# A gated scan inside an eight-core macaron block: levels in two VectorE operations, more filler matmuls, orders made anew

## The chip, the cores and the metric

The kernel runs on the 8 cores of one Trainium2 chip. Each pair of cores works on one of four sequences: both do the whole sequence's early layers, and each ends with its own half of the rows. There is no exchange between cores. The metric is the device time in microseconds of the slowest core. Of one execution there is a hardware profile of every core.

## What is computed

The input `x` is (4, 512, 128). The reference, cut to its outline:

```python
x = x + 0.5 * L0_ffn(layernorm(x))   # MoE, 8 experts of width 176, top 2, silu(gate) * up
x = x + L0_attn(layernorm(x))        # gated linear attention: a scan over the 512 rows
x = x + 0.5 * L0_ffn(layernorm(x))
x = x + 0.5 * L1_ffn(layernorm(x))   # MoE, 8 experts of width 512, top 2
x = x + L1_attn(...)                 # spiking attention, 16 heads
x = x + 0.5 * L1_ffn(layernorm(x))
```

and the scan in `L0_attn`, one head of width 128:

```python
def step(S, inp):
    qt, kt, vt, gt = inp                      # k = 1 - sigmoid(lg), g = log_sigmoid(lg)
    S = jnp.exp(gt)[..., None] * S + kt[..., None] * vt[..., None, :]
    return S, jnp.einsum('bhd,bhde->bhe', qt, S)
```

## The kernel before

**Chunks and calls.** A sequence of 512 rows is held as two chunks of 256 (`c` = 0, 1), turned so that features lie on the partitions. A MoE layer on a chunk is a call: `up0.i`, `spread0.i`, `down0.i`, `end0.i` with i = 0 to 3 for the first kind (calls 0 and 1 ahead of the scan, 2 and 3 behind it), `up1.j`, `down1.j`, `sum1.j` with j = 0 to 2 for the second. Each product in fp32 quality is three matmuls of high and low parts; the low parts come from a subtraction on VectorE or GpSimd (`h_lo` at L1107 and L1205, weights at L1275 and L1295). `norm.n` are the layer norms (n = 2, 3 ahead of the two scan chunks, 4, 5 behind them), `route.r` the routers: logits, best two, places, gates; `turn.0` prepares projection weights.

**The scan without a loop.** The 256 rows of a chunk are two blocks of 128. Inside a block the scores come from seven levels, h = 1, 2, 4, ... 64: at level h, pairs of half-blocks of h rows are joined. Four rows of the chunk's buffer `gw` matter: `gq`, `gk`, `gF` (the decay from a half-block's start) and `gR` (the decay to its end). At each level VectorE makes the even half-blocks of X from `gk * gR` (the k side, L768) and the odd ones from `gq * gF` (the q side, L776), and then takes `gR` of the even (L779) and `gF` of the odd half-blocks (L783) on by the neighbour's last column. TensorE multiplies X with itself, and VectorE copies the wanted part of the scores through a mask (`score`, L836). Level 0 needs less. After the levels come "decayed k" (L787) and "decayed q" (L791), the state (`kv`, L797, L803), the output, its gate (L809), its norm (L814) and the sum into `x` (L823). The scan of chunk 1 starts from the state of chunk 0.

**Orders.** Every engine runs a list of steps written out in the file, `TENSOR_ORDER`, `SCALAR_ORDER`, `VECTOR_ORDER`, `GPSIMD_ORDER`; `scan.1:5-8` are steps 5 to 8 of chunk 1's scan. The lists interleave the end of call 1, the scans and the start of call 2. Semaphores alone decide when a step may run. The steps of the scan on TensorE are q, forget, v, gate in, level 0, gate, levels 1 to 3, self, levels 4 to 6, turn k, kv, o, turn o, out (0 to 17).

**Fillers.** `keep_busy` issues matmuls on a tile of zeros whose result nobody reads. `idle.0` are nine groups of 5 in the scan, each of which waits for a named VectorE step; `idle.5` are twelve groups of 3 at the start that wait for nothing; others stand in the spikes' attention:

```python
IDLE_START, IDLE_NEXT, IDLE_STEP, IDLE_EARLY = 20, 3, 5, 12
IDLE = [[(0, "k side 5"), (0, "decayed q"), (0, "gated"), (0, "add"), (1, "q side 0"), (1, "k side 2"), (1, "k side 4"),
         (1, "k side 5"), (1, "k side 6")],
```

**Weights.** The second kind's weights come in 16 pieces through a ring of four; `split1.0` on ScalarE (L1287) rounds a piece, `split1.0` on GpSimd (L1295) makes its low part in two halves (32 steps).

Of the kernel before, what the change touches and what calls it, by code (L numbers as in the profile page):

```python
# [129 lines left out]
SCAN_STEPS_V = ["q side 0", "decay q 0", *[f"{what} {n}" for n in range(1, LV)  # L130
                                           for what in ("k side", "q side", "decay k", "decay q")],
# [26 lines left out]
def in_order(text):  # L158
# [13 lines left out]
    idle.5:0-1 norm.0:0 norm.1:0 idle.5:2-3 route.0:0 up0.0:0-3 route.1:0 route.0:1 up0.0:4 idle.5:4-5 spread0.0:0  # L172
    idle.5:6 up0.0:5 spread0.0:1 up0.0:6 idle.5:7 spread0.0:2 idle.5:8-10 up0.0:7-8 down0.0:0 spread0.0:3 up0.0:9
    spread0.0:4 up0.0:10 down0.0:1-2 spread0.0:5 up0.1:0-1 down0.0:3-5 up0.1:2 end0.0:0 route.1:1 idle.5:11 up0.1:3
    turn.0:0 spread0.1:0 up0.1:4 turn.0:1 up0.1:5-6 norm.2:0 spread0.1:1 up0.1:7-8 spread0.1:2 down0.1:0 scan.0:0-1
    up0.1:9 spread0.1:3 scan.0:2 up0.1:10 scan.0:3 spread0.1:4 scan.0:4 down0.1:1 scan.0:5-6 down0.1:2 spread0.1:5
    scan.0:7 down0.1:3-5 scan.0:8-9 end0.1:0 scan.0:10-13 idle.0:0 norm.3:0 scan.0:14 scan.1:0-1 scan.0:15 scan.1:2-3
    scan.0:16 scan.1:4-7 idle.0:1-2 scan.0:17 scan.1:8-10 idle.0:3-5 norm.4:0 scan.1:11 idle.0:6 scan.1:12-13
    route.2:0 up0.2:0 scan.1:14 up0.2:1 scan.1:15 up0.2:2 route.2:1 up0.2:3 scan.1:16 up0.2:4 idle.0:7-8 spread0.2:0
    scan.1:17 up0.2:5-6 spread0.2:1 up0.2:7-8 spread0.2:2 norm.5:0 up0.2:9-10 route.3:0 spread0.2:3 down0.2:0  # L180
    up0.3:0-1 down0.2:1 spread0.2:4 down0.2:2 up0.3:2 spread0.2:5 up0.3:3 route.3:1 down0.2:3 up0.3:4 spread0.3:0
    up0.3:5 down0.2:4 spread0.3:1 down0.2:5 up0.3:6 end0.2:0 spread0.3:2 up0.3:7 down0.3:0 up0.3:8-9 spread0.3:3
    up0.3:10 norm.6:0 down0.3:1 spread0.3:4 up1.0:0-1 spread0.3:5 down0.3:2-5 up1.0:2 end0.3:0 route.4:0 up1.0:3-4
    down1.0:0 up1.0:5 down1.0:1 up1.0:6-7 down1.0:2 norm.7:0 up1.0:8 down1.0:3 sum1.0:0 route.5:0 down1.0:4
    up1.0:9-10 down1.0:5 sum1.0:1 down1.0:6-7 sum1.0:2 up1.0:11-12 down1.0:8 up1.0:13 down1.0:9 sum1.0:3 down1.0:10
    up1.0:14 down1.0:11 up1.0:15 down1.0:12 up1.1:0 sum1.0:4 down1.0:13 up1.1:1 sum1.0:5 down1.0:14 up1.1:2-3
    sum1.0:6 down1.0:15 down1.1:0 up1.1:4 sum1.0:7 down1.1:1-2 norm.8:0 up1.1:5-6 sum1.1:0 fire.0:0 up1.1:7 fire.0:1
    down1.1:3 up1.1:8 down1.1:4 up1.1:9 down1.1:5-6 sum1.1:1 up1.1:10-11 down1.1:7 up1.1:12 sum1.1:2 down1.1:8-9
    up1.1:13-14 sum1.1:3 down1.1:10-12 sum1.1:4 up1.1:15 sum1.1:5 down1.1:13 sum1.1:6 down1.1:14-15 sum1.1:7 norm.9:0
    fire.1:0-1 idle.1:0-1 idle.2:0-4 look.0:0-4 idle.3:0-4 idle.4:0-1 norm.10:0 idle.4:2 up1.2:0-1 route.6:0  # L190
    up1.2:2-3 down1.2:0 up1.2:4-5 down1.2:1-2 up1.2:6-7 down1.2:3-4 up1.2:8 sum1.2:0 down1.2:5 up1.2:9-10 sum1.2:1
# [1319 lines left out]
```

## Time and profile before

| | us |
|---|---|
| median of 3 runs | 210.83 |
| lowest and highest | 210.76, 211.0 |
| profiled execution, whole | 211.37 |
| its span, core 0 (slowest) | 209.6 |
| its spans, all cores | 205.9 to 209.6 |
| TensorE busy (matmuls) | 194.7 (93%) |
| VectorE busy | 167.5 (80%) |
| ScalarE, GpSimd busy | 108.2, 100.5 |

Busy time is that of the page of core 0. A matmul's end is modelled, and matmuls overlap, so TensorE can be "busy" and still wait a little before each one. The bracket behind an instruction, if there is one, is the idle time of its engine before it and what ended it. A row marked xN merges N instructions.

### The profile page before, as it was taken

How to read it: one execution, taken by the hardware profiler on the slowest of the kernel's cores; microseconds unless marked ns; L12 is line 12 of the kernel's file. 1: busy time of each engine (PE TensorE's matmuls, PEld its weight loads, DVE VectorE, ACT ScalarE, POOL GpSimd, SP SyncE). 2: the span in 40 equal slices, each digit the busy share in tenths (PEclk: the TensorE clock that was granted, in tenths of full speed). 3: DMA queues.
4: the chain of work that ended last, by engine and by line, in shares of the span. 5: the costliest groups of instructions: out<-in, count | busy, mean ns of one | idle time of the engine just before them, and what ended most of it. 6: DMA issues, size and time to landing. Idle time of an engine off the chain costs nothing.

```text
span 209.6 us, 4437 instructions; the slowest of 8 cores (205.9 to 209.6 us)
## 1 busy us (share of the span) xinstructions
PE 194.7 (93%) x1536; PEld 181.4 (87%) x1536; DVE 167.5 (80%) x520; ACT 108.2 (52%) x267; POOL 100.5 (48%) x108
## 2 busy tenths in 40 slices
PE   7979999997899999999999999999985859999992
PEld 5879998896699898999999999999974647999991
DVE  3778878799859899988769989899887856389872
ACT  2387767751351283765578566665641000477460
POOL 7308898951511108999765553353461202044520
PEclk9999999999769999999999999999999975999998
DMA  5999231210020003030000000000000000000000
GB/s 125 250 315 327 73 103 62 90 55 0 2 100 3 0 0 72 33 100 3 0 0 5 0 5 0 0 3 0 0 0 2 3 0 0 3 2 3 0 2 25
DMA packets 5240, 9.25 MB, mean 44 GB/s; under 512 B 698, under 2 KB 1850, under 8 KB 5218
## 3 DMA queue, kind: packets, MB, share of 16 engines
q1 hardware_dynamic: 4930, 8.87, 14.2%
q8 instruction: 12, 0.20, 0.4%
q10 hardware_dynamic: 288, 0.10, 0.2%
q14 instruction: 10, 0.08, 0.1%
HBM read 8.84 MB, written 0.13 MB: 43 GB/s over the span
## 4 chain that ended last, share of the span: by engine, by line
PE 65%; DVE 8%; issue 2%; POOL 1%; ACT 0%; DVEq 0%; ACTq 0%
PE bank L399 60%; PE bank L1240 3%; PE bank L515 1%; POOL arstd L864 1%; DVE x L1252 1%; DVE astats L881 1%; DVE gw L875 1%; DVE scores_sum L836 1%; DVE spk L900 1%; DVE stats L482 1%; DVE gw L768 1%; DVE x_own L1252 0%; ACT y_buf L1230 0%; DVE gw L776 0%; DVE gw L779 0%
## 5 line engine op out<-in xcount | busy, mean ns | idle before, releaser
L399 PE MATMUL bank<-xT_hi,w_hi 128*128 128x256 f32 x184 | 54.7, 297 | 1.3 <-DVE hid L1059 1.1
L399 PE MATMUL bank<-xT_lo,w_hi 128*128 128x256 f32 x184 | 51.9, 282 | 0.0
L399 PE MATMUL bank<-xT_hi,w_lo 128*128 128x256 f32 x184 | 51.6, 280 | 0.0
L1183 ACT ACTIVATE hid<-bank,cols 128x256 f32<-128x256 f32 x96 | 38.9, 474 | 20.0 <-PE bank L399 19.2
L1205 POOL TENSOR_TENSOR h_lo<-hid,h_hi 128x512 fp32r<-128x512 f32 x21 | 28.0, 1335 | 39.9 <-DVE h_hi L1195 39.9
L399 PE MATMUL bank<-h_hi,w_hi 128*128 128x256 f32 x140 | 41.6, 297 | 1.7 <-POOL h_lo L1107 1.7
L399 PE MATMUL bank<-h_lo,w_hi 128*128 128x256 f32 x140 | 39.5, 282 | 0.0
L399 PE MATMUL bank<-h_hi,w_lo 128*128 128x256 f32 x140 | 39.3, 281 | 0.0
L399 PEld LDWEIGHTS bank<-xT_hi,w_hi 128*128 128x128 f32 x184 | 34.7, 189 | 3.2 <-issue 1.8
L399 PEld LDWEIGHTS bank<-xT_hi,w_lo 128*128 128x128 f32 x184 | 34.7, 189 | 0.2 <-issue 0.2
L399 PEld LDWEIGHTS bank<-xT_lo,w_hi 128*128 128x128 f32 x184 | 34.6, 188 | 0.1
L1195 DVE CAST h_hi<-hid 128x512 fp32r<-128x512 f32 x48 | 25.2, 533 | 7.3 <-PE bank L399 4.2
L399 PE MATMUL bank<-idle_rows 128*128 128x256 bf16 x179 | 27.8, 314 | 1.9 <-POOL idle_rows L1447 1.1
L399 PEld LDWEIGHTS bank<-h_hi,w_hi 128*128 128x128 f32 x140 | 26.4, 188 | 2.4 <-POOL h_lo L1107 1.6
L1107 POOL TENSOR_TENSOR h_lo<-h_buf,h_hi 128x512 fp32r<-128x512 f32 (+1 forms) x21 | 25.3, 1211 | 6.4 <-ACT h_hi L1098 6.2
L399 PEld LDWEIGHTS bank<-h_hi,w_lo 128*128 128x128 f32 x140 | 26.4, 189 | 0.0
L399 PEld LDWEIGHTS bank<-h_lo,w_hi 128*128 128x128 f32 x140 | 26.4, 188 | 0.0
L399 PEld LDWEIGHTS bank<-idle_rows 128*128 128x128 bf16 x179 | 19.2, 113 | 7.1 <-POOL idle_rows L1447 1.1
L1295 POOL TENSOR_TENSOR w_lo<-raw,w_hi 128x256 fp32r<-128x256 f32 x32 | 23.7, 760 | 2.0 <-ACT w_hi L1287 2.0
L1053 ACT ACTIVATE s_buf<-bank 128x256 f32<-128x256 f32 x44 | 16.4, 380 | 14.0 <-PE bank L399 13.9
L1205 DVE TENSOR_TENSOR h_lo<-hid,h_hi 128x512 fp32r<-128x512 f32 x27 | 20.7, 767 | 0.5
L1059 DVE TENSOR_TENSOR hid<-bank,s_buf 128x256 f32<-128x256 f32 x44 | 18.0, 417 | 2.8 <-ACT s_buf L1053 2.4
(173 smaller groups left out, 345.3 us busy)
## 6 DMA issues: line engine op xcount, KB each, us to landing
raw<-in_w SPq DMA_DIRECT2D x16, 256.0 KB, 2.8
rows<-in_rows SPq DMA_DIRECT2D x1, 772.5 KB, 11.5
gw<-in_w SPq DMA_DIRECT2D x3, 256.0 KB, 6.4
gw<-in_w SPq DMA_DIRECT2D x1, 512.0 KB, 8.2
gw<-in_w SPq DMA_DIRECT2D x1, 448.0 KB, 9.8
gw<-in_w SPq DMA_DIRECT2D x1, 384.0 KB, 7.4
gw<-in_wt SPq DMA_DIRECT2D x1, 320.0 KB, 10.6
x<-in_x SPq DMA_DIRECT2D x2, 128.0 KB, 2.6
```

Source lines behind the costliest of these rows:

```text
L399: return nc.tensor.matmul(dst, lhsT, rhs, start=start, stop=stop)
L482: nc.vector.bn_stats(stats[:, c, t, :], src[:, t, :]).then_inc(done, 1)
L515: last = nc.tensor.transpose(side(c)[:, cut(t)], rows_[t], ident)
L768: nc.vector.tensor_tensor(xe, ke, re, ALU.mult).then_inc(v, 1)
L1053: nc.scalar.activation(s_buf[:, n % 2, :], half_of(UP[n % 2], 0), ACT.Silu).then_inc(f_silu, 1)
L1059: nc.vector.tensor_tensor(half_of(hid[:, G % 4, :], t % 2), half_of(UP[n % 2], 1), s_buf[:, n % 2, :], ALU.mult).then_inc(f_hp, 1)
L1107: engine.tensor_tensor(h_lo[:, G % RING, 0:w], h_buf[:, G % 2, 0:w], h_hi[:, G % RING, 0:w].bitcast(F32), ALU.subtract).then_inc(done, 1)
L1183: nc.scalar.activation(half_of(hid[:, G % 4, :], k), half_of(UP[G % 2], k), ACT.Silu, bias=cols[:, t:t + 1]).then_inc(m_silu, 1)
L1195: nc.vector.tensor_copy(h_hi[:, G % RING, :], hid[:, G % 4, :]).then_inc(m_hi, 1)
L1205: engine.tensor_tensor(h_lo[:, G % RING, :], hid[:, G % 4, :], h_hi[:, G % RING, :].bitcast(F32), ALU.subtract).then_inc(done, 1)
L1240: last = nc.tensor.transpose(half_of(SPREAD, 0)[:, cut(t)], y_buf[:, X % 2, cut(t)], ident)
L1295: nc.gpsimd.tensor_tensor(flat(w1_lo, low, low + w), raw1[:, k % W1_RING, part * w * P:(part + 1) * w * P], flat(w1_hi, low, low + w).bitc ...
```

## The change

- **Levels in two operations.** For levels 1 to 6 one VectorE operation, `sides`, writes both sides: its inputs and its output run over alternating blocks, from `gk` and `gR` for the even half-blocks and from `gq` and `gF` for the odd ones. A second one, `decays`, takes both decays on. To that end the rows are put in the order gk, gq, gR, gF in `gw`, and level 0 has only "q side 0" and "decay 0". The 33 VectorE steps of a scan become 21.
- **Fillers.** `idle.6`: ten groups of 3 matmuls that wait for nothing (the first waits for call 1's `h_buf`, which is long done there), among the products of both scans. Five stand ahead of `norm.4:0` and five between it and `spread0.2:0`.
- **Orders.** All four lists are new. Among the moves: on VectorE `up0.1:10` stands behind scan steps 0 to 3 (levels 0 and 1) where it stood behind 0 to 8, and `down0.1:5` ahead of level 2; `turn.0:0` and `route.1:1` on TensorE move ahead of call 1; `centre` on GpSimd goes to the front; GpSimd's `split1.0:14-21` stand between `norm.4:0` and `scan.1:0`.

```diff
-SCAN_STEPS_V = ["q side 0", "decay q 0", *[f"{what} {n}" for n in range(1, LV)
-                                           for what in ("k side", "q side", "decay k", "decay q")],
+SCAN_STEPS_V = ["q side 0", "decay 0", *[f"{what} {n}" for n in range(1, LV) for what in ("sides", "decays")],
...
-IDLE_START, IDLE_NEXT, IDLE_STEP, IDLE_EARLY = 20, 3, 5, 12
-IDLE = [[(0, "k side 5"), (0, "decayed q"), (0, "gated"), (0, "add"), (1, "q side 0"), (1, "k side 2"), (1, "k side 4"),
-         (1, "k side 5"), (1, "k side 6")],
+IDLE_START, IDLE_NEXT, IDLE_STEP, IDLE_EARLY, IDLE_FREE = 20, 3, 5, 12, 10
+IDLE = [[(0, "sides 5"), (0, "decayed q"), (0, "gated"), (0, "add"), (1, "q side 0"), (1, "sides 2"), (1, "sides 4"),
+         (1, "sides 5"), (1, "sides 6")],
...
-            rows_ = [gw[:, c, n, :] for n in range(11)]
+            rows_ = [gw[:, c, n, :] for n in (1, 3, 2, 0, 4, 5, 6, 7, 8, 9, 10)]
...
+        def alternating(two_rows, h):
+
+            partitions, (row, _), _ = two_rows.ap
+            return bass.AP(two_rows.tensor, two_rows.offset, [partitions, [2 * h, W // (2 * h)], [row + h, 2], [1, h]])
+
+        def last_of_other(row, h):
+
+            partitions, _ = row.ap
+            return bass.AP(row.tensor, row.offset + 2 * h - 1, [partitions, [2 * h, W // (2 * h)], [-h, 2], [0, h]])
...
+            elif what == "sides":
+
                 h = LEVELS[lv]
...
+                if lv == 1:
+                    dve.wait_ge(s, SCAN_S["decay"])
+                    dve.wait_ge(v, V["decay 0"])
                 else:
-
-                    dve.wait_ge(v, V[f"decay k {lv}" if lv else "q side 0"])
-                    nc.vector.tensor_tensor(fo, fo, last_of(fe, h), ALU.mult).then_inc(v, 1)
+                    dve.wait_ge(v, V[f"decays {lv - 1}"])
+                    dve.wait_ge(pt, SCAN_T.index(f"level {lv - 2}") + 1)
+                nc.vector.tensor_tensor([gX0, gX1][lv % 2].rearrange("p (s two h) -> p s two h", two=2, h=h),
+                                        alternating(gw[:, c, 0:2, :], h), alternating(gw[:, c, 2:4, :], h),
+                                        ALU.mult).then_inc(v, 1)
+            elif what == "decays":
+
+                h = LEVELS[lv]
+                both = alternating(gw[:, c, 2:4, :], h)
+                nc.vector.tensor_tensor(both, both, last_of_other(gF, h), ALU.mult).then_inc(v, 1)
...
+            if i == 6:
+                if k == 0:
+                    pe.wait_ge(f_h, 2 * G0)
+                keep_busy(SPREAD, IDLE_NEXT)
+                return
```

The scan in the new order on TensorE and VectorE:

```
TENSOR  ... scan.0:5-7 down0.1:4-5 scan.0:8-9 end0.1:0 scan.0:10 idle.0:0 idle.6:0 scan.0:11-12 norm.3:0 scan.0:13 idle.0:1
        scan.1:0-1 scan.0:14 scan.1:2-3 scan.0:15 scan.1:4-5 idle.6:1 scan.0:16 idle.0:2 idle.6:2 scan.0:17 scan.1:6-7
        idle.0:3 idle.6:3 idle.0:4 scan.1:8-10 idle.6:4 idle.0:5 norm.4:0 scan.1:11-12 route.2:0 scan.1:13 up0.2:0
        idle.6:5 scan.1:14 idle.0:6 up0.2:1-2 scan.1:15 up0.2:3 idle.6:6 scan.1:16 idle.0:7 up0.2:4 scan.1:17 route.2:1
        idle.6:7 up0.2:5 idle.0:8 idle.6:8-9 spread0.2:0 ...
VECTOR  ... scan.0:0-1 up0.1:9 down0.1:4 scan.0:2-3 up0.1:10 score.0:0 down0.1:5 scan.0:4-5 score.0:1-2 scan.0:6-9 score.0:3
        scan.0:10 end0.1:0 norm.3:0 scan.0:11 norm.3:1 scan.0:12-13 norm.3:2 scan.0:14-15 norm.3:3 score.0:4 scan.0:16
        scan.1:0-2 ...
```

## Rows read from the trace of the kernel before

**Rows 1.** The list of cores.

```profile
core 0: 209.6 us, clock 0.964
core 1: 208.7 us, clock 0.965
...
core 5: 205.9 us, clock 0.979
...
core 7: 207.8 us, clock 0.981
```

**Rows 2.** TensorE's granted clock in 40 slices of core 0's span.

```profile
PEclk9999999999769999999999999999999975999998
```

**Rows 3.** Windows of core 0; columns: window, length, busy by engine, clock, DMA.

```profile
45.00:50.00 5.00, 3.74 (x31) 3.46 (x30) 4.88 (x15) 1.20 (x4) 2.10 (x3) 1.00 0.02 5
...
55.00:60.00 5.00, 4.41 (x22) 4.30 (x21) 3.01 (x8) 3.00 (x9) 3.07 (x5) 0.50 0.15 54
...
sum 35.00, PE 32.84 PEld 29.89 DVE 30.27 ACT 12.34 POOL 8.75; mean PE 4.69 PEld 4.27 DVE 4.32 ACT 1.76 POOL 1.25
```

**Rows 4.** The same windows, 45 to 80 us, of core 5: their sum.

```profile
sum 35.00, PE 32.05 PEld 28.68 DVE 31.55 ACT 12.34 POOL 10.68; mean PE 4.58 PEld 4.10 DVE 4.51 ACT 1.76 POOL 1.53
```

**Rows 5.** Timeline of VectorE, core 0: level 4 and after; "decayed k".

```profile
49.65 0.28 DVE L768 TENSOR_TENSOR gw<-gw 128x128 f32<-128x128 f32 x1
...
50.05 0.28 DVE L779 TENSOR_TENSOR gw<-gw 128x128 f32<-128x128 f32 x1
50.37 0.29 DVE L783 TENSOR_TENSOR gw<-gw 128x128 f32<-128x128 f32 x1
50.58 0.28 DVE L768 TENSOR_TENSOR gw<-gw 128x128 f32<-128x128 f32 x1
...
53.45 0.42 DVE L787 TENSOR_TENSOR gw<-gw 128x256 f32<-128x256 f32 x1
53.78 0.24 DVE L435 BATCH_NORM_AGGREGATE mom<-stats 128x2 f32<-128x6 f32 x2
```

**Rows 6.** Timelines of VectorE and GpSimd, core 0, at 45.5 us.

```profile
45.53 1.36 DVE L779 TENSOR_TENSOR gw<-gw 128x128 f32<-128x128 f32 x1
...
45.42 1.32 POOL L1107 TENSOR_TENSOR h_lo<-h_buf,h_hi 128x512 fp32r<-128x512 f32 x1 [0.37 <-ACT h_hi L1098]
```

**Rows 7.** Waits of TensorE, core 0, 42 to 82 us: in total, times, longest.

```profile
PE bank L399 <- POOL h_lo L1107: 1.3, 1, 1.3
```

**Rows 8.** Timeline of TensorE, core 0: two runs of fillers.

```profile
63.99 1.25 PE L399 MATMUL bank<-idle_rows 128*128 128x256 bf16 x10
...
67.99 1.80 PE L399 MATMUL bank<-idle_rows 128*128 128x256 bf16 x15
```

**Rows 9.** Timelines of TensorE: norm 3's and output's turn; cores 0, 1, 5.

```profile
55.70 0.69 PE L515 MATMUL bank<-consts,xn 128*128 128x128 f32 x2 [0.59 <-DVE xn L488]
61.55 0.39 PE L704 MATMUL bank<-consts,gw 128*128 128x128 f32 x2
...
55.38 0.48 PE L515 MATMUL bank<-consts,xn 128*128 128x128 f32 x1 [0.21 <-DVE xn L488]
59.73 0.41 PE L704 MATMUL bank<-consts,gw 128*128 128x128 f32 x2
...
54.88 0.44 PE L515 MATMUL bank<-consts,xn 128*128 128x128 f32 x2 [0.74 <-DVE xn L488]
58.85 0.41 PE L704 MATMUL bank<-consts,gw 128*128 128x128 f32 x2
```

**Rows 10.** Timeline of TensorE, core 0: `turn.0:0`.

```profile
31.07 1.05 PE L399 MATMUL bank<-centre,gw 128*128 128x128 f32 x8
```

**Rows 11.** GpSimd, core 0: timeline at `scan.1:0`; the page's group of weight halves.

```profile
78.50 0.69 POOL L441 TENSOR_TENSOR arstd<-amom,small 128x2 f32<-128x2 f32 x1 [9.85 <-DVE amom L437]
...
L1295 POOL TENSOR_TENSOR w_lo<-raw,w_hi 128x256 fp32r<-128x256 f32 x32 | 23.7, 760 | 2.0 <-ACT w_hi L1287 2.0
```

**Rows 12.** Window of core 0 in the second kind's calls; columns as in rows 3.

```profile
130.00:140.00 10.00, 10.00 (x86) 10.00 (x85) 9.05 (x27) 6.91 (x18) 3.60 (x4) 1.00 0.01 2
```

More of the change, by code:

```diff
@@ L171 @@
 TENSOR_ORDER = in_order("""
[L172 to L191, printed above, removed]
@@ L233 @@
-GPSIMD_ORDER = in_order("""
-    norm.0:0 norm.1:0 split0.0:0-1 down0.0:0 split0.0:2 down0.0:1 split1.0:0-1 down0.0:2 split1.0:2-3 turn.0:0
-    split1.0:4 turn.0:1 norm.2:0 split1.0:5-9 down0.1:0-1 split1.0:10-11 down0.1:2-5 norm.3:0 split1.0:12-15 scan.0:0
-    norm.4:0 scan.1:0 split1.0:16-19 norm.5:0 down0.2:0-2 split1.0:20-22 down0.2:3 split1.0:23-24 down0.2:4-5
-    split1.0:25 down0.3:0 split1.0:26 down0.3:1 norm.6:0 down0.3:2 split1.0:27 down0.3:3-5 split1.0:28-29 down1.0:0
-    norm.7:0 down1.0:1-3 split1.0:30 down1.0:4-5 split1.0:31 down1.0:6 down1.1:0-1 norm.8:0 down1.1:2-6 fire.0:0
-    norm.9:0 fire.1:0 look.0:0 norm.10:0 down1.2:0-6""")
+    idle.5:0-1 norm.0:0 idle.5:2-3 norm.1:0 route.0:0 up0.0:0-1 idle.5:4 up0.0:2 idle.5:5 route.1:0 route.0:1
@@ new lines @@
+    up0.0:3-4 idle.5:6-7 spread0.0:0 idle.5:8 up0.0:5 spread0.0:1 idle.5:9-10 up0.0:6-7 down0.0:0 spread0.0:2
+    route.1:1 turn.0:0 spread0.0:3 up0.0:8-10 spread0.0:4 down0.0:1-3 spread0.0:5 up0.1:0-1 idle.5:11 spread0.1:0
+    down0.0:4-5 up0.1:2 end0.0:0 spread0.1:1 up0.1:3 turn.0:1 up0.1:4-5 spread0.1:2 up0.1:6 norm.2:0 up0.1:7-8
+    down0.1:0 scan.0:0 spread0.1:3 scan.0:1-2 up0.1:9-10 down0.1:1 spread0.1:4 scan.0:3-4 down0.1:2-3 spread0.1:5
+    scan.0:5-7 down0.1:4-5 scan.0:8-9 end0.1:0 scan.0:10 idle.0:0 idle.6:0 scan.0:11-12 norm.3:0 scan.0:13 idle.0:1
@@ new lines @@
+GPSIMD_ORDER = in_order("""
+    turn.0:0 norm.0:0 norm.1:0 split0.0:0-1 down0.0:0 split0.0:2 down0.0:1 split1.0:0-2 down0.0:2 split1.0:3-6
+    turn.0:1 norm.2:0 split1.0:7-8 down0.1:0 split1.0:9-10 down0.1:1 split1.0:11 down0.1:2-5 norm.3:0 split1.0:12-13
+    scan.0:0 norm.4:0 split1.0:14-21 scan.1:0 split1.0:22-24 norm.5:0 split1.0:25 down0.2:0-4 split1.0:26-27
+    down0.2:5 down0.3:0 split1.0:28-31 down0.3:1 norm.6:0 down0.3:2-5 down1.0:0-1 norm.7:0 down1.0:2-6 down1.1:0-2
+    norm.8:0 down1.1:3-6 fire.0:0 norm.9:0 fire.1:0 look.0:0 norm.10:0 down1.2:0-6""")
```

124 lines of the change are left out of this document (60 added, 64 removed).

## The prediction

> **What bounds the kernel now.** I read the list of cores first. The time is that of the slowest core: core 0 with a span of 209.6 us, and 211.37 us for the whole profiled execution, so 1.77 us lie around the span. The median of the three runs shown is 210.83, 0.54 below the profiled one. The spans differ by 3.7 us between cores, and the granted clock goes with them: 0.964 on core 0, 0.979 and 0.981 on cores 5 and 7 [rows 1]. The slices of core 0's page show two dips of TensorE's granted clock, near the middle of the first half (the scan) and near the four fifths (the spikes' attention) [rows 2]. Only the first lies where the change works.
>
> The windows of core 0 over 45 to 80 us tell how the engines stand in the scan. TensorE idles 1.26 us in 45:50, VectorE is busy 4.88 of 5; in 55:60 TensorE's clock is 0.50, that is 1.2 instead of 2.4 GHz; ahead of the fall the engine had waited (45:50) and run narrow products. Over the 35 us TensorE has 2.16 us idle on core 0 [rows 3] and 2.95 on core 5, whose clock stayed at 1.00 [rows 4]. VectorE's chain (levels, decays, scores) therefore decides when TensorE's products may run, and TensorE covers part of its waits with 45 fillers. After 82 us TensorE has next to no idle time until 153 (one of those stretches of ten: 10.00 of 10.00 busy [rows 12]), so what is won or lost at the end of the scan is handed on to the end unchanged.
>
> **What the low clock costs.** It can be read between cores. From the turn of the third norm to the turn of chunk 0's output core 0 takes 61.55 - 55.70 = 5.85 us, core 1 59.73 - 55.38 = 4.35, core 5 58.85 - 54.88 = 3.97 [rows 9]. So the dip costs core 0 1.9 us and core 1 0.4. Without it they would end at 207.7 and 208.3; core 7, which has none in the scan, ends at 207.8. The slowest core of a scan without dip is at about 208.3, not 209.6: this is the most that holding the clock can give, 1.3 us against the profiled run.
>
> **The merged VectorE operations.** Per level and chunk four operations of 128 columns (k side, q side, two decays) become two of 256. In undisturbed rows one of 128 starts 0.21 us ahead of the next (50.37 to 50.58); where it must wait for its forerunner 0.32 (50.05 to 50.37); one of 256 takes 53.78 - 53.45 = 0.33 [rows 5]. A whole level now takes 50.58 - 49.65 = 0.93 [rows 5]; afterwards 2 x 0.33 and one dependent wait of 0.32 - 0.20 = 0.12, 0.78. Six levels and two chunks: 12 x 0.15 = 1.8 us less on VectorE. No row shows an operation whose two blocks lie a row apart. Upper bound: 0.41 for one, as two of 128, and nothing is saved; lower bound: the 0.33 of the plain one. I take 0.33, since the levels' operations are strided already and cost the same at every block size.
>
> The Trainium skill (Vector Engine (DVE) Microarchitecture Reference, section Measured stream behaviour on trn2) puts an operation at about 1.04 ns a column and 75 ns besides, free of the hop between blocks as long as two adjacent words are read together. By that, 12 operations fewer per chunk are 24 x 75 ns = 1.8 us, and the trace's own 0.21 and 0.33 agree.
>
> **The order on VectorE.** TensorE's one long wait in the scan is 1.3 us for h_lo of the last group of call 1, at 49.11 [rows 7]. What was late ahead of it is `up0.1:10` on VectorE: it stood behind scan steps, the last of which took 1.36 us instead of 0.28 while GpSimd ran its 1.32 us subtraction [rows 6]. In the new order `up0.1:10` comes after levels 0 and 1 only, three operations of 128 and one score earlier, and `down0.1:5` ahead of level 2. That is 0.2 x 3 + 0.35, about 1 us, and up to 1.1 more if the stretched operation is no longer in front. So most of the 1.26 us goes, and call 1 ends 1 to 1.5 us earlier. The third norm is next: its `moments` stand ahead of "decayed k" now, so the 0.6 us wait for its reciprocal root is mostly covered too.
>
> **The fillers.** Ten groups of `IDLE_NEXT` = 3 are 30 more matmuls on idle_rows. Fifteen take 1.80 us and ten 1.25 [rows 8], so each costs 0.11: 30 x 0.109 = 3.3 us of TensorE's queue. They wait for nothing, so where TensorE isn't waiting anyway they cost their full price. Five groups stand ahead of `norm.4:0`, five between it and `spread0.2:0`, together with the last three gated groups, whose gates are long open by then.
>
> **The ledger of TensorE, 45 to 80 us, on a core without dip.** Waits now: 2.95 idle [rows 4] and 45 x 0.109 = 4.9 in fillers, 7.85 us in all. That is what VectorE's chain needs now. With 1.8 from the merged operations and 1.3 from the order it needs 4.75. But the fillers occupy 75 x 0.109 = 8.2 in any case. So after the change TensorE's own queue sets the pace here, and VectorE is ahead. The saving on VectorE doesn't reach the end; the fillers take its place. Time there: 8.2 - 7.85 = +0.35, and 0.4 for idle time that remains at gates (between 0 and 1.3; call 1's last group and the third norm still wait a little): +0.75. Against it stand waits too short for a gap in the record, since a matmul's record of 0.28 overlaps the next start: none to 1.0 us, I take -0.3.
>
> **The other orders.** Products that turn the output weights (`turn.0:0`, 8 records, 1.05 us at 31.07 [rows 10]) and `route.1:1` move ahead into the start, where TensorE waits for weights and where eleven filler groups stand. What they leave behind is work that TensorE needn't do at 31. Bounds -1.05 and, if they push something at the start, +0.5; I take -0.5. `centre` on GpSimd goes ahead of `norm.0:0`, hidden: GpSimd idles before that step. Calls 1.0 and 1.1 to 153 are TensorE-bound, their reordering costs nothing while h_lo is ahead. `fire.0:7` moves behind the last levels of call 1.1 on VectorE, which has some idle time there: 0 to 0.4, I take 0.
>
> GpSimd gets eight halves of `split1.0` between `norm.4:0` and `scan.1:0`, of 0.76 us each, where it now idles 9.85 us [rows 11]. They run beside the router of call 2. They don't delay `scan.1:0`, which has that idle time for it. But an operation of VectorE with both inputs in SBUF stands still until GpSimd's ends [rows 6]; about seven such are on that stretch, at half of 0.76 each 2.6 us. The lead of VectorE, 8.2 - 4.75 = 3.4 us by the ledger, covers it.
>
> **Sum.** 208.3 (slowest core without a dip) + 0.75 - 0.3 - 0.5 = 208.25 for the span, and 1.77 around it: 210.0. That the median of before is 0.54 below its profiled run tells that core 0's long dip isn't in each run; the clean figure needs no such correction, but a short dip on some core (0.4, as on core 1) may stay, on one run in three: +0.1. **Forecast 210.1 us**, 0.35% faster than 210.83.
>
> **Rivals.**
> - *The clock holds and the queue is slack (faster by more).* Hidden waits 1.0, no idle time left and 1.05 from the start: 208.3 + 0.35 - 1.0 - 1.05 = 206.6, 208.4 with what is around it. That is the floor; a likely value is 209.0. For it: every row of TensorE from 60 on is "full", which a hidden wait would be too. Against it: 0.109 for each of 15 fillers is dense.
> - *A draw.* The runs' median owes little to the long dip (211.37 against 210.83), and the fillers' price cancels the rest: 210.83 - 0.5 + 0.45 = 210.8.
> - *Slower: fillers on the path.* 0.35 + 1.3 idle time at gates and no gain at the start, and the clock still falls on a core, because TensorE still waits for the third norm's xn: 208.3 + 1.65 + 0.4 + 1.77 = 212.1 at worst, 211.6 likely. It decides once what is left of waits at the gates is over 0.9 us.
> - *Slower: GpSimd's pieces hold VectorE in call 2's router.* If the stalls are a full 0.76 each, 5.3 us, they exceed the lead of 3.4 by 1.9, late at `spread0.2:0`; half of it in fillers there: +1.0, 211.1 to 211.4. The Trainium skill (SBUF — State Buffer, section Who interferes with whom) has a VectorE instruction with two SBUF inputs fully blocked by a GpSimd one that reads SBUF, for the whole of it; the 1.36 us in the row agrees.
> - *The merged operation isn't cheaper* (0.41): VectorE's lead falls by 1.8 to 1.6 us; on its own it changes nothing at the end, and so has no chance of its own.
>
> **Chances.** Forecast 0.38, faster by more 0.19, draw 0.21, fillers on the path 0.14, GpSimd 0.08. The measurement tells about 0.2% (0.42 us) from no change. Faster: 0.19 and nearly all of 0.38, less what of it falls above 210.41: 0.54. Same: 0.21 and the 0.03 of it: 0.24. Slower: 0.22. The range that leaves out no more than 2 in 10 runs from 208.7 to 211.5; the forecast's own is 209.5 to 210.6.
>
> **What would show it.** Right: on VectorE two operations per level, 0.33 apart; no wait over 0.5 us at the last `down0.1`; clock 1.00 from 45 to 80 on most cores; the third norm's turn some 2 us earlier than now, and the stretch from it to `spread0.2:0` about 3 us longer (27 of the 30 fillers are in it, and `up0.2:5`); TensorE dense and VectorE with more idle time from 60 to 80. Wrong: a clock of 0.5 in the scan on three cores; waits of TensorE on gates or h_buf in call 2; VectorE operations of 0.7 to 1.3 us there; a merged operation above 0.4.

## The result: 0.8% slower, where 0.35% faster was forecast

The changed kernel took 212.74 us, the median of eight runs; seven lie between 212.20 and 214.21, and the eighth, in which the four cores of one die ran at a clock of about 0.81, is left out of the comparisons. Eight runs of the kernel before on the same chips gave 211.06. The ratio is 1.0083, with a 95% interval of 1.0064 to 1.0103. The forecast was 210.1, its range 208.7 to 211.5: the result lies outside it, and on the other side.

The list of cores of the changed kernel's profiled execution:

```profile
core 0: 210.1 us, clock 0.973
core 1: 209.5 us, clock 0.982
core 2: 209.0 us, clock 0.998
...
core 5: 207.7 us, clock 0.998
core 6: 210.4 us, clock 0.973
core 7: 210.3 us, clock 0.972
```

Against [rows 1] the clocks are higher and the spans no shorter: core 5 went from 205.9 us at 0.979 to 207.7 at 0.998. The execution took 214.21 us, so 3.8 us lie around the slowest span, where it was 1.77. The granted clock in 40 slices (core 6):

```profile
PEclk9999999999999999999999999999998885999998
```

The dip of [rows 2] in the scan is gone, the later one in the spikes' attention is not. The windows of core 5, 45 to 80 us, columns as in [rows 3], sum row as in [rows 4]:

```profile
55.00:60.00 5.00, 5.00 (x46) 4.89 (x45) 3.58 (x12) 3.82 (x12) 1.43 (x2) 1.00 0.14 52
...
sum 35.00, PE 34.38 PEld 31.17 DVE 30.17 ACT 13.63 POOL 16.00; mean PE 4.91 PEld 4.45 DVE 4.31 ACT 1.95 POOL 2.29
```

TensorE has 0.6 us idle instead of 2.95, as forecast, and VectorE is busy for 1.4 us less. The merged level, its `sides` (L779) and its `decays` (L786), in VectorE's timeline:

```profile
52.45 0.42 DVE L779 TENSOR_TENSOR gw<-gw 128x256 f32<-128x256 f32 x1
52.80 0.42 DVE L786 TENSOR_TENSOR gw<-gw 128x256 f32<-128x256 f32 x1
```

They start 0.35 us apart (0.32 to 0.35 in the pairs that nothing parts), so the merged step costs what was assumed. So where is the loss? Three turns on TensorE give it: norm 3's, the first gate product of call 2 (spread0.2:0), and norm 5's, all on core 5.

```profile
54.37 0.44 PE L520 MATMUL bank<-consts,xn 128*128 128x128 f32 x2
...
78.19 1.37 PE L397 MATMUL bank<-idle_rows 128*128 128x256 bf16 x11
79.32 0.48 PE L397 MATMUL bank<-gT,spread 128*128 128x256 f32 x2
...
81.56 0.38 PE L520 MATMUL bank<-consts,xn 128*128 128x128 f32 x2
```

The same three in the kernel before: 54.88 [rows 9], and

```profile
76.51 0.48 PE L399 MATMUL bank<-gT,spread 128*128 128x256 f32 x2
...
81.03 0.44 PE L515 MATMUL bank<-consts,xn 128*128 128x128 f32 x2
```

Norm 3 comes only 0.5 us earlier (the forecast had 2), spread0.2:0 2.8 us later; the stretch between them is 3.3 us longer (the forecast had 3). Norm 5's turn is 0.5 us later, since other work now stands ahead of spread0.2:0. To see it all along, I counted on each core how much of its real work (products other than fillers) TensorE had done, each weighted by its dense spacing (0.118 us for 256 columns). How late the changed kernel reaches equal work, median of eight cores: -0.2 us at 28, +1.1 at 33, **+1.9 at 37**, +1.5 at 46, -0.7 at 70, +1.5 at 80, +1.0 from 105 to 145, **+1.65 from 181 to the end**. The loss arises ahead of the scan and after 145 us; between, the changed kernel wins 2.6 us from 37 to 70 us and loses 2.2 of them again by 80.

Ahead of the scan, the waits of TensorE from 20 to 46 us on core 5 (total, times, longest), changed kernel first, then before:

```profile
PE bank L397 <- DVE hid L1067: 1.2, 3, 0.6
PE bank L397 <- DVE h_buf L1100: 0.5, 1, 0.5
```
```profile
PE bank L399 <- POOL h_lo L1107: 0.4, 1, 0.4
```

What stands behind them, in the changed kernel's timelines of VectorE and GpSimd:

```profile
23.43 1.26 DVE L1115 TENSOR_TENSOR h_lo<-h_buf,h_hi 128x512 fp32r<-128x512 f32 x1 [0.54 <-ACT h_hi L1106]
26.64 1.35 DVE L1349 TENSOR_SCALAR gw<-gw,cols 128x128 f32<-128x128 f32 x1
28.11 0.41 DVE L1100 TENSOR_TENSOR h_buf<-bank,hid 128x256 f32<-128x256 f32 x1
...
23.41 2.59 POOL L1303 TENSOR_TENSOR w_lo<-raw,w_hi 128x256 fp32r<-128x256 f32 x3
26.62 1.28 POOL L1115 TENSOR_TENSOR h_lo<-h_buf,h_hi 128x512 fp32r<-128x512 f32 x1 [0.62 <-ACT h_hi L1106]
```

The same two operations in the kernel before:

```profile
23.00 0.69 DVE L1107 TENSOR_TENSOR h_lo<-h_buf,h_hi 128x512 fp32r<-128x512 f32 x1
...
24.21 0.28 DVE L1341 TENSOR_SCALAR gw<-gw,cols 128x128 f32<-128x128 f32 x1
```

In the changed kernel VectorE's h_lo ran beside GpSimd's split pieces (L1303), and the scaling (L1349, part of `turn.0`) beside GpSimd's own h_lo (L1115). h_buf came late, and so did end0.0, at 31.22 us in place of 28.76. That these two made the others late is so far argued; d1 and c4 below test it.

### The profile page after: what moved, and what is told of

It is laid out like the page before. It is cut to its first block and busy times, and to the rows that moved or that the text cites. A ratio compares the mean times of both kernels' runs of the same rounds, so it can differ in the third digit from the quotient of the medians.

```text
span 210.4 us, 4475 instructions; the slowest of 8 cores (207.7 to 210.4 us)
## 1 busy us (share of the span) xinstructions
PE 195.9 (93%) x1566; PEld 181.8 (86%) x1566; DVE 165.6 (79%) x496; ACT 107.7 (51%) x267; POOL 101.4 (48%) x108
## 5 line engine op out<-in xcount | busy, mean ns | idle before, releaser
L397 PE MATMUL bank<-h_hi,w_hi 128*128 128x256 f32 x140 | 41.1, 293 | 0.0
L397 PE MATMUL bank<-idle_rows 128*128 128x256 bf16 x209 | 31.5, 306 | 1.6 <-POOL idle_rows L1455 1.1
L1115 POOL TENSOR_TENSOR h_lo<-h_buf,h_hi 128x512 fp32r<-128x512 f32 (+1 forms) x21 | 25.5, 1222 | 8.4 <-ACT h_hi L1106 8.3
L1303 POOL TENSOR_TENSOR w_lo<-raw,w_hi 128x256 fp32r<-128x256 f32 x32 | 24.4, 783 | 7.4 <-ACT w_hi L1295 7.4
L397 PEld LDWEIGHTS bank<-idle_rows 128*128 128x128 bf16 x209 | 21.8, 111 | 6.9 <-POOL idle_rows L1455 1.1
L1203 DVE CAST h_hi<-hid 128x512 fp32r<-128x512 f32 x48 | 23.2, 489 | 5.6 <-PE bank L397 3.4
L1213 DVE TENSOR_TENSOR h_lo<-hid,h_hi 128x512 fp32r<-128x512 f32 x27 | 22.7, 841 | 0.6
```

The lines of the kernel that those rows point to most:

```text
L397: return nc.tensor.matmul(dst, lhsT, rhs, start=start, stop=stop)
L1115: engine.tensor_tensor(h_lo[:, G % RING, 0:w], h_buf[:, G % 2, 0:w], h_hi[:, G % RING, 0:w].bitcast(F32), ALU.subtract).then_inc(done, 1)
L1203: nc.vector.tensor_copy(h_hi[:, G % RING, :], hid[:, G % 4, :]).then_inc(m_hi, 1)
L1213: engine.tensor_tensor(h_lo[:, G % RING, :], hid[:, G % 4, :], h_hi[:, G % RING, :].bitcast(F32), ALU.subtract).then_inc(done, 1)
L1303: nc.gpsimd.tensor_tensor(flat(w1_lo, low, low + w), raw1[:, k % W1_RING, part * w * P:(part + 1) * w * P], flat(w1_hi, low, low + w).bitc ...
```

## The experiments

All kernels have the merged steps. Time alone is a blunt measure here (intervals of some 0.3%), so I also give the median of the eight cores' spans, averaged over all runs that were compared, as its difference to the kernel before on the same chip (207.6 to 207.8 us; for the changed kernel, whose record has no spans of before beside it, to 207.6); the mean span of those cores whose clock was 0.995 or more, called "full clock" (before: 206.4 to 206.5 where at least fifteen such cores were read; the other rows rest on 3 to 24 cores); and what lies between the slowest span and the time.

```
run                              ratio (95%)             median core  full clock  around
before                           1                        0           206.5       1.80
changed                          1.0083 (1.0064-1.0103)  +1.5         208.5       2.86
a1 merged steps, old orders      1.0002 (0.9974-1.0031)  -0.7         206.0       2.13
a2 changed, no fillers           1.0072 (1.0042-1.0103)  +1.1         206.8       2.14
a3 changed, old orders early     1.0047 (1.0021-1.0073)  +0.2         207.2       2.87
a4 changed, old orders late      1.0056 (1.0033-1.0079)  +0.7         207.7       2.37
b1 old at both ends, 10 groups   0.9991 (0.9975-1.0006)  -0.5         206.8       2.38
b2 old at both ends, none        0.9975 (0.9952-0.9998)  -0.6         205.4       2.15
b3 old at both ends, 5 groups    1.0025 (1.0001-1.0048)  +0.1         206.9       2.13
b4 changed, 5 groups             1.0109 (1.0084-1.0135)  +2.3         207.9       2.14
c1 b1, GpSimd's pieces later     1.0362 (1.0327-1.0398)  +6.7         -           2.29
c2 changed, same edit            1.0484 (1.0429-1.0539)  +8.7         -           2.98
c3 a1 and 10 groups              1.0111 (1.0080-1.0142)  +1.7         208.4       2.57
c4 a3, GpSimd's list changed     1.0244 (1.0208-1.0279)  +4.4         -           2.64
d1 changed, early pieces old     1.0238 (1.0194-1.0282)  +3.2         209.2       2.97
d2 b1, all pieces as before      1.0169 (1.0130-1.0208)  +2.4         209.6       2.47
d3 d2 without fillers            1.0174 (1.0117-1.0232)  +2.5         208.8       2.11
d4 changed, all pieces as before 1.0361 (1.0330-1.0391)  +6.2         -           2.91
e1 b2, router first              1.0010 (0.9990-1.0031)  -0.3         206.1       2.13
e2 a1 and 2 groups               0.9947 (0.9921-0.9973)  -1.5         205.8       2.14
```

**a1, the merged steps alone.** The four order strings of before, without `idle.6`:

```diff
-    ... "k side 5" "q side 5" "decay k 5" "decay q 5" ...
+    ... "sides 5" "decays 5" ...      (at the old q side's and decay q's places)
```

> The kernel before with the merged VectorE steps alone: all four orders are those of before (each pair of side steps at the place of the old q side, each pair of decays at that of the old decay q), and there is no filler group idle.6. Theory M (the merged operations are the part that gains, and the loss of the change lies in its orders and fillers): the scan's waits shrink by some of the 1.8 us that the merging takes from VectorE, and the rest of the program is that of before, so 209.3 to 210.6 us against about 211.0. Rival N (the merged operations give nothing by themselves, since TensorE waits in the scan for something else, or only reaches the low clock sooner): 210.8 to 211.3. Rival O (the merged operations are themselves the loss): 212 or more.

The median core gains 0.7 us, a core with full clock 0.6. The time, 210.72 us, lies between the ranges of M and N: in time nothing is left of the gain (1.0002), and one reason is that 0.33 us more lie around the span (2.13 against 1.80, each within 0.05 in all runs). So the merged steps gain inside the program, less than the 1.8 us by which they relieve VectorE.

**a2, the fillers out of the changed kernel.**

```diff
-    ... idle.0:0 idle.6:0 scan.0:11-12 ...
+    ... idle.0:0 scan.0:11-12 ...          (and so for all ten)
```

> The changed kernel without its ten filler groups (30 products of idle.6 left out), everything else kept. Theory F (the fifteen behind norm.4 lie on TensorE's path, where the lag behind the kernel before grew by 2.3 us between 70 and 80 us): 210.4 to 211.4 against 212.7 for the changed kernel; the low clock may come back in the scan on some core and take up to 1.9 of it away. Rival H (the fillers only fill time that TensorE would have waited anyway, and hold the clock): 212.7 or more, with granted clock under 1 between 60 and 80 us.

The time, 212.23 us, lies between F and H, and the reasons of both are there: 1.77 us faster on a core with full clock (208.54 to 206.77), but 0.5 on the median core, since the clock falls more often (mean 0.977 in place of 0.986). Core 5, 55 to 60 us, now without fillers:

```profile
55.00:60.00 5.00, 5.00 (x31) 4.59 (x32) 2.33 (x8) 3.19 (x10) 1.43 (x2) 0.67 0.15 45
```

31 products in place of 46, at a clock of 0.67; it fell at 55 to 60 us, and not behind 60 as H had it. The fillers do hold the clock, and win back 1.3 us of their price of 1.8 with it.

**a3 and a4, the old orders ahead of the scan and from end0.3 on; b1, both.**

```diff
 four orders:  [before's, up to scan.0:0 on TensorE, ScalarE, VectorE; down0.1:5 on GpSimd]   a3, b1
               [the changed ones]
               [before's, from behind end0.3:0 (GpSimd: down0.3:5)]                              a4, b1
```

> The changed kernel with the orders of before on all four engines up to the first step of the scan (norm.0 to norm.2, route.0 and .1, up0.0, spread0.0, turn.0 and what goes with them; on GpSimd up to down0.1:5), the changed orders from there on. Theory E (the new early orders lose 1.4 to 1.9 us between 28 and 39 us, and nothing gives it back): 211.0 to 211.5 against 212.7. Rival G (VectorE's chain sets the end of the scan, and an earlier start only waits there): 212.4 to 212.9.

> The changed kernel up to end0.3 (about 106 us), and from there the orders of before on all four engines. Theory L (the new orders of calls 1.0 to 1.2 lose the 0.6 to 1.0 us by which the lag grows after 145 us): 211.7 to 212.2 against 212.7. Rival C (that part of the lag is the granted clock between 150 and 180 us, which falls on some cores whatever the order): 212.5 to 212.9.

> The changed kernel with the orders of before at both ends (up to the first step of the scan, and from end0.3 on); the merged steps, the ten filler groups and the changed orders between the scan's start and end0.3 are kept. Theory A (the two order losses add: by the median core span over all runs the early orders cost 1.4 us and the late ones 0.9): a median core span of 206.8 us against 207.6 before and 209.1 changed, so 210.0 to 210.5 us in time. Rival B (they share one cause, VectorE's lead, and do not add): a median core span of 207.7 or more, so 211.0 or more.

The early orders are worth 1.4 us (209.14 to 207.73; 1.3 at full clock), the late ones 0.9, and b1 has 2.0 of the 2.3 of both (at full clock 1.7 of 2.2). The equal-work curve of a3 shows +0.05 at 37 us, and its lead over the changed kernel stays between 1.2 and 1.7 us from 46 us to the end. That is theory E's loss and that it lasts, though a3's time (211.79 us) is 0.3 above E's range; L's range was met (211.87). Of A it is the sum that comes near: b1's median core is 207.1, where A had 206.8 and B 207.7. In the late part, TensorE's waits from 144 to 162 us on core 5 of the changed kernel, and of a4:

```profile
PE bank L520 <- DVE x L1260: 1.0, 1, 1.0
PE bank L397 <- DVE xT_lo L497: 0.9, 1, 0.9
PE bank L1248 <- DVE x L1260: 0.8, 1, 0.8
PE bank L1248 <- ACT y_buf L1238: 0.7, 1, 0.7
```
```profile
PE bank L1251 <- ACT y_buf L1241: 1.4, 2, 0.7
PE bank L400 <- DVE xT_lo L500: 0.9, 1, 0.9
PE bank L523 <- DVE x L1263: 0.8, 1, 0.8
```

3.4 us against 3.1. The stretch from end0.3 to norm 9's turn on core 5, changed and a4:

```profile
105.85 0.42 PE L1138 MATMUL bank<-consts,acc 128*128 128x128 f32 x2
...
159.43 0.44 PE L520 MATMUL bank<-consts,x 128*128 128x128 f32 x2 [0.97 <-DVE x L1260]
```
```profile
106.33 0.43 PE L1141 MATMUL bank<-consts,acc 128*128 128x128 f32 x2
...
159.26 0.44 PE L523 MATMUL bank<-consts,x 128*128 128x128 f32 x2 [0.77 <-DVE x L1263]
```

53.58 us in the changed kernel and 52.93 in a4, the same as in the kernel before.

**b2, b3, b4, fewer fillers.** b2 is b1 with `idle.6` out; b3 and b4 are b1 and the changed kernel without `idle.6:5-9`.

> The same with the orders of before at both ends, and none of the ten filler groups. What differs from a1 is only the order between the scan's start and end0.3. Theory A: the fillers cost 1.8 us on a core whose clock is not lowered and 0.5 us over all cores, since the clock falls more often without them, so a median core span of 206.3 and 209.5 to 210.1 us in time; it is then also 0.6 us below a1 (206.9), the worth of the new middle orders. Rival Z (the middle orders are worth nothing, only the fillers and the two ends matter): a median core span as in a1, 206.8 to 207.0.

> The same with the orders of before at both ends and only the five filler groups ahead of norm.4 (idle.6:0-4). Theory P (the fillers ahead of norm.4 stand in waits and are free, those behind it lie on TensorE's path at 0.109 us a product, 15 x 0.109 = 1.6 us): a median core span of 205.3 to 206.0, 1.0 to 1.6 us below b1, at the clock of b1, so 208.6 to 209.4 us. Rival Q (the price is of those ahead of norm.4 as much as of those behind it): half way between b1 and b2 on a core with a full clock. Rival R (the clock falls again without the five behind norm.4): a median core span no lower than that of b2.

> The changed kernel with only the five filler groups ahead of norm.4 (idle.6:0-4), all else kept. Theory P: a median core span of 207.6 to 208.1 us against 209.1, so 211.2 to 211.8 in time. Rival R (the clock falls without the five behind norm.4, as it does without all ten): 208.6 or more, the 208.6 of the run without any.

b2 equals b1 on the median core and is 1.4 us faster at full clock (five cores). Its median core does not beat a1's (rival Z): without fillers the changed middle orders are worth nothing there. With the ten groups they are worth much, as c3 shows below. Theory P falls twice: without the five groups behind norm.4 both kernels are slower. It isn't rival R's reason either, as b3's clock is that of b1 (0.985). (b4's trace was 0.6 us late at 33 us already, ahead of any of these, so its size is not all theirs.) In b3, ScalarE on core 2:

```profile
78.47 0.63 ACT L1296 ACTIVATE w_hi<-raw 128x512 fp32r<-128x512 f32 x1 [1.82 <-DMA raw<-in_w]
79.00 0.64 ACT L1062 ACTIVATE s_buf<-bank 128x256 f32<-128x256 f32 x2
```

A piece of the split waits 1.8 us for its weights, and s_buf stands behind it in ScalarE's queue; hid and TensorE follow (1.4 us of waits for hid on this core). Over b3's eight cores the wait for the weights is 0.2 to 2.5 us, in b1 at most 0.5. An earlier end of the scan alone does not make it: in b2, without any of the ten groups, it is at most 0.4. Why the transfer is so late in b3 stays open.

**c1, c2, c4, one engine's list alone.**

```diff
-    norm.4:0 split1.0:14-21 scan.1:0 split1.0:22-24          (GpSimd, c1 and c2)
+    norm.4:0 scan.1:0 split1.0:14-24
```

> Kernel b1 (orders of before at both ends, ten filler groups, changed middle) with one edit: on GpSimd the eight pieces split1.0:14-21 stand behind scan.1:0 and not ahead of it. Theory S (GpSimd's pieces beside VectorE stretch five of its operations between 67 and 75 us by about 1.6 us in all, such as 1.00 us for the 128x256 product of 0.42, and so hold the router and spread0.2:0): a median core span 0.8 to 1.6 us under b1's 207.1, so 205.5 to 206.3; spread0.2:0 at 78.5 to 79.2 us instead of 80. Rival T (the lead of VectorE covers them, as the forecast had it, or the same pieces stretch as much where they come next): 206.9 to 207.3.

> The changed kernel with that one edit on GpSimd and nothing else (split1.0:14-21 behind scan.1:0). Theory S: a median core span of 207.5 to 208.3 us against 209.1, time 211.2 to 212.0. Rival T: 208.9 to 209.4, time 212.5 to 213.

> The changed kernel with the orders of before up to the scan's first step on TensorE, ScalarE and VectorE, but GpSimd's changed one (split1.0:3-6 ahead of turn.0:1 and norm.2:0). Theory W (the early loss lies in what TensorE, ScalarE and VectorE do first: h_buf and hid come later for spread0.1 because end0.0, norm.2 and turn.0 stand in their queues, not in GpSimd's pieces): a median core span as in a3, 207.5 to 208.0 us. Rival X (the loss is GpSimd's pieces ahead of turn.0:1 and norm.2:0): 208.6 or more, near the changed kernel's 209.1.

All three stall for another reason than either theory had. ScalarE in c2, core 5 (c1 has the same wait, 6.18 us):

```profile
80.59 0.63 ACT L1297 ACTIVATE w_hi<-raw 128x512 fp32r<-128x512 f32 x1 [6.12 <-DMA raw<-in_w]
```

The raw weights come in a ring of four; a slot is free when GpSimd has subtracted. With GpSimd's pieces behind scan.1:0, which waits for the scan, ScalarE's copy waits for the transfer, and the scan's own gate (gw) stands behind it in ScalarE's queue: TensorE waits 5.0 us for it. In c4 it is the other way round, on GpSimd, core 5:

```profile
32.88 0.73 POOL L1305 TENSOR_TENSOR w_lo<-raw,w_hi 128x256 fp32r<-128x256 f32 x1 [3.74 <-ACT w_hi L1297]
```

GpSimd waits 3.7 us for ScalarE's rounded piece, norm.2's reciprocal root stands behind it (34.81 us in place of 30.63), and TensorE waits 3.1 us for hid. GpSimd's and ScalarE's places for the pieces belong together, so c1 and c2 say nothing on S, and the times nothing on W. But up to 33 us, ahead of its stall, c4 is only 0.3 us late, where the changed kernel is late by more than 1, and the scaling has its old length:

```profile
24.02 0.28 DVE L1351 TENSOR_SCALAR gw<-gw,cols 128x128 f32<-128x128 f32 x1
```

So GpSimd's new list alone doesn't make the early loss up to there, nor the long scaling; the new lists of the other three engines have to be in it.

**d1, d2, d3, d4, the pieces moved on both engines,** each behind the same neighbour as in the old orders.

> The changed kernel; only the pieces split1.0 of ScalarE and GpSimd in the early part are put back behind the same neighbours as in the orders of before (on GpSimd 0-1, 2-4 ahead of turn.0:1 instead of 0-2, 3-6). Theory K (the early loss comes from more pieces beside VectorE: its 1.35 us for the 128x128 scaling at L1349 and 1.26 us for h_lo at L1115, and so end0.0 2.5 us later): a median core span of 207.6 to 208.3 us against 209.1. Rival J (the loss is TensorE's own list, end0.0 and norm.2 behind more of up0.1, as the three engines' lists fit together): 208.8 to 209.4.

> Kernel b1 with every split1.0 piece, on ScalarE and on GpSimd alike, behind the same neighbour as in the orders of before (in the middle: GpSimd's 14-15 ahead of scan.0:0, 16-19 behind scan.1:0; ScalarE's 10-14 later). This is the edit that c1 made on GpSimd alone. Theory S (the pieces beside VectorE between 67 and 77 us cost about 1.6 us of stretched operations and hold spread0.2:0; where ScalarE's waited on their copies, s_buf was late): a median core span of 205.5 to 206.4 us against b1's 207.1. Rival T (they cost as much where they now stand): 206.8 to 207.4.

> d2 without the ten filler groups. By what b1 and b2 showed (207.14 and 207.07: equal over all cores, 1.4 us less on a core with a full clock, more low clock), within 0.3 us of d2 if S falls. If S holds, TensorE waits less for VectorE in the middle, and the fillers then stand in no wait, so 0.5 to 1.5 us below d2. If it is above d2 by 0.5 or more, the fillers' hold on the clock is worth more than they cost.

> The changed kernel, all four orders and fillers, but every split1.0 piece of ScalarE and GpSimd behind the same neighbour as in the orders of before. Theory K and S together (the pieces' places, early and middle, are what the new orders lose): a median core span of 206.5 to 207.8 us against 209.1, time 210.0 to 211.5. If only one of the two holds: 207.8 to 208.5. If neither: 208.8 or more.

d1, d2 and d4 are all slower than the kernels they start from, far above every range that was expected; only the curve of equal work tells something. d1 is late by 1.1 us at 37 us where the changed kernel is by 1.9: the places of the early pieces are worth 0.8 us. But they don't work through the stretched operations, as theory K had it, for both are still there, on core 5 of d1 (and on all eight cores alike):

```profile
23.89 1.08 DVE L1117 TENSOR_TENSOR h_lo<-h_buf,h_hi 128x512 fp32r<-128x512 f32 x1
...
26.91 1.35 DVE L1351 TENSOR_SCALAR gw<-gw,cols 128x128 f32<-128x128 f32 x1
```

Only h_lo is 0.2 us shorter. With c4 it follows that the long scaling comes with the new lists of the other engines; what the two stretched operations cost TensorE, no run isolates. Then TensorE waits 1.7 us for GpSimd's h_lo, since the pieces now stand ahead of `down0.1:0`. d2 bears on S. VectorE's "decayed k" of the scan of chunk 1 and a router step, in b1 and then in d2, both core 5:

```profile
67.93 1.00 DVE L791 TENSOR_TENSOR gw<-gw 128x256 f32<-128x256 f32 x1 [0.16 <-PE bank L398]
69.66 0.58 DVE L602 TENSOR_TENSOR lean<-best 128x4 f32<-128x4 f32 x1
```
```profile
69.32 0.43 DVE L792 TENSOR_TENSOR gw<-gw 128x256 f32<-128x256 f32 x1 [0.16 <-PE bank L399]
70.94 0.16 DVE L603 TENSOR_TENSOR lean<-best 128x4 f32<-128x4 f32 x1
```

GpSimd's pieces do stretch VectorE's operations, and moving them away takes the stretching out. (The Trainium skill, SBUF — State Buffer, section Who interferes with whom, has such a GpSimd instruction block VectorE's; the trace agrees, 1.00 against 0.43 us.) Yet the kernel got slower. It is 0.6 us behind b1 at 60 us and still 0.6 at 80, so taking the stretching out between them gave nothing: it was not what held call 2. From 84 to 92 us d2 loses 2 more: GpSimd now makes the pieces there, ahead of its h_lo, and VectorE's h_buf waits for that twice (0.98 and 1.31 us on core 5). d3 is 0.9 us ahead of d2 by equal work at 80 us, but its median span is no shorter (clock 0.979 against 0.983): within the 0.3 us that was expected if S falls. d4's median core is 4.7 us above the changed kernel's, about the sum of what d1 (1.7) and d2 (2.9) lost against theirs, and tells nothing further.

**c3 and e2, fillers in the old orders.** c3 puts the ten groups at their same neighbours; e2 only two, in one wait:

```diff
-    end0.1:0 scan.0:10-13 idle.0:0 norm.3:0
+    end0.1:0 scan.0:10-13 idle.0:0 idle.6:0-1 norm.3:0          (e2)
```

> Kernel a1 (merged steps, all orders of before) with the ten filler groups at the same neighbours in TensorE's old order: what the fillers alone do. Theory U (they stand in waits until norm.4 and keep the clock, and most of the fifteen products behind norm.4 delay real work, since TensorE waits there for nothing in a1): on a core with a full clock 1.0 to 1.8 us slower than a1, but the scan's low clock gone, so a median core span of 207.0 to 207.8 us against a1's 206.9, with less spread between the cores. Rival V (they cost nothing anywhere and only spare the clock): 205.9 to 206.4.

> Kernel a1 (merged steps, all orders of before) with two filler groups, six products of 0.109 us = 0.65 us, in the one wait ahead of norm.3 (TensorE waits 0.73 us for xn there). Theory V2 (a filler is free where TensorE waits, and a second less of idle time ahead of 55 us spares some of the low clock between 55 and 60 us): a median core span of 206.2 to 206.7 us against a1's 206.9. Theory U (the low clock follows from the later waits, and six products put norm.3 later by 0 to 0.2 us): 206.8 to 207.1.

The wait that e2 aims at, on core 5 of a1, and the fillers in e2:

```profile
53.85 0.69 PE L521 MATMUL bank<-consts,xn 128*128 128x128 f32 x2 [0.73 <-DVE xn L494]
```
```profile
52.76 1.36 PE L398 MATMUL bank<-idle_rows 128*128 128x256 bf16 x11
```

Ten groups cost a1 2.4 us, on the median core and at full clock: 30 products of 0.109 are 3.3, so only 0.9 fell into waits. That is above the range of theory U. b1 has the same ten groups, mostly behind the same neighbours, in the changed middle orders, and there they cost the median core nothing (b1 against b2): with the groups in, the changed middle is 2.3 us faster than the old one (-0.5 against +1.7). So the middle orders and the fillers were made for each other, and either alone misjudges the pair. Two groups gain 0.8 us on the median core (mean clock 0.986 against 0.977) and cost a core with full clock nothing (205.8 against 206.0): theory V2. e2 is 0.5% faster than the kernel before, and beats the changed one by 1.4% by the two ratios.

**e1, the router of call 2 first.**

```diff
-    up0.2:3 scan.1:20 norm.5:0 route.2:9                          (VectorE; route.2:1 on
+    up0.2:3 route.2:9 scan.1:20 norm.5:0                           TensorE ahead of scan.1:17)
```

> Kernel b2 (orders of before at both ends, changed middle, no fillers) with the last step of call 2's router, route.2:9 with its gT, ahead of scan.1:20 and norm.5:0 on VectorE instead of behind them, and route.2:1 ahead of scan.1:17 on TensorE. Theory R (in the changed middle gT stands behind the update of x, which waits 0.5 us for TensorE, and the statistics; spread0.2:0 waits for it, though the pieces' stretching of VectorE is not what decides): spread0.2:0 0.8 to 1.5 us earlier than b2's, a median core span of 206.0 to 206.5 us against b2's 207.1, time 209.3 to 210.2. Rival (another wait, on hid, takes its place at once, as 0.4 us of it was there in b2): 206.9 to 207.2.

TensorE at the start of call 2 on core 5, b2 and then e1:

```profile
78.75 0.50 PE L398 MATMUL bank<-gT,spread 128*128 128x256 f32 x2 [0.25 <-DVE gT L631]
79.69 0.39 PE L398 MATMUL bank<-xT_hi,w_hi 128*128 128x256 f32 x1 [0.44 <-DVE hid L1068]
```
```profile
76.36 0.50 PE L398 MATMUL bank<-gT,spread 128*128 128x256 f32 x2
78.28 0.39 PE L398 MATMUL bank<-xT_hi,w_hi 128*128 128x256 f32 x1 [1.42 <-DVE hid L1068]
```

The wait for gT is gone, and that for hid took its place, 1.42 us: the rival. (b2's core 5 also ran at the low clock in the scan. By equal work over all cores e1 is 0.2 us ahead at 80 and at 105, and it was so at 28 already, ahead of the edit.)

## Why the prediction was wrong

The forecast was 208.35 us for the slowest span, with its 0.1 for a short dip, and 1.77 around it. Over the seven runs the two were 210.00 and 2.86. So 1.65 us of the miss lie in the span and 1.1 outside it. b1, which has the old orders at both ends and the rest of the change, divides the first: its slowest span is 208.5 on average, where the forecast without its -0.5 for the orders is 208.85. The orders at both ends then cost 1.5 us on the slowest core, where -0.5 was forecast: 2.0 too little, and 0.4 too much for the rest.

1. **"The other orders, -0.5": the step that failed.** The early orders cost 1.3 to 1.4 us (a3): an error of 1.9. I had looked at what TensorE no longer needs to do at 31 us, and not at what the moved work meets on the other engines. Ahead of the scan TensorE waits 1.7 us in place of 0.6 on core 5, for hid and h_buf of VectorE, whose scaling took 1.35 us in place of 0.28 beside GpSimd's h_lo. The places of the pieces are worth 0.8 us (d1), but not by this stretching, which stays; which moves make the rest is open. My upper bound, +0.5, covered no stall.
2. **"Calls 1.0 and 1.1 ... their reordering costs nothing": failed, 0.65 us** on core 5 from end0.3 to norm 9, 0.9 on the median core (a4). 0.3 of it is in TensorE's waits; the rest I can't place.
3. **"1.77 around it": failed, 1.1 us.** The merged kernels with up to five filler groups have about 2.13, constantly; those with ten groups 2.1 to 4.2, varying from run to run.
4. **The ledger of the scan, +0.75 - 0.3: right in size, and partly by luck.** b1 measures it: at full clock 206.8 us against 206.4 before on the same chip, +0.4 where +0.45 was forecast. (Taken as a remainder, 2.0 less 1.3 and 0.9, it would be -0.2; but b1 shows that the two orders cost less together than by themselves.) The dip went, TensorE became dense, the merged steps took 0.35. But the two halves of the sum were off and cancel. VectorE's chain without the new fillers should have won 7.85 - 4.75 = 3.1 us and won 1.0 (b2: 205.4, of five cores); the fillers should have taken 8.2 - 4.75 = 3.45 back and took 1.4 (b1 against b2). "VectorE is ahead" by 3.4 us was too much: TensorE waits for gT and hid at the start of call 2 (b2, e1), where the changed orders' last filler groups stand.
5. **"They don't delay ... the lead of VectorE covers it": right in outcome, not in reason.** The stretching is there, 0.57 us more on one product, and the middle didn't gain by its removal (d2). But it was not a lead of 3.4 us that covered it.
6. **"The most that holding the clock can give, 1.3 us."** The clock of the scan held as said, and a dip in the spikes' attention stayed on cores 0, 1, 4, 6 and 7; over all runs, cores at 0.968 to 0.976 average 210.2, those at full clock 208.5. My base of 208.3 from cores 1 and 7 had such a dip in it already, so this was no error.

The rival "fillers on the path" came nearest to the time (211.6 to 212.1), but not as the mechanism: the fillers cost the median core 0.5 us net (a2), the orders at both ends 2.0 (b1).

## What to carry over

An order written for four in-order queues is one schedule: here its gains and losses could be told apart by putting back whole stretches between points that both orders pass in the same state, while one engine's list alone stalled. Fillers are worth their price inside a wait that is seen in the trace: in the old orders 6 products there gained 0.8 us, and 30 spread over the scan cost 2.4; in the changed middle, which leaves TensorE more waits, the same 30 cost the median core nothing. Before an operation is blamed because it is seen stretched, look whether it is still stretched in the run that won the time back. And a step moved to where its engine is idle has still to be followed to every engine that shares its operands and queues.

## What the runs showed besides

- The time around the slowest span goes with the kernel: 1.76 to 1.84 us in all runs of before, 2.07 to 2.21 in a1, a2, b2, b3, b4, d3, e1 and e2, and 2.1 to 4.2 in the eleven kernels with ten filler groups. From 1551 products (b3) to 1566 (b1) it begins to vary. What it consists of no trace shows; it stays open.
- What the low clock costs over a whole run is the price of some sixteen to twenty fillers at 0.109 us: full-clock cores and slow-clocked ones lie 1.7 us apart in the changed kernel (208.5, and 210.2 at 0.968 to 0.976), 2.2 in before (206.5, and 208.7 at 0.960 to 0.968).
- Not tried, and so open: which of the early moves besides the pieces' places, turn.0:0 or route.1:1 or another, makes the rest of the early loss, and by which wait.
